# GpSimd weighs a third tile of values and only issues scatters; four expert blocks are gathered; new orders on every engine

## The chip, the cores and the metric

One core of a Trainium2 chip runs the kernel. The metric is the device time of one execution in microseconds (us). The engines are TensorE (PE in the profile), VectorE (DVE), ScalarE (ACT), GpSimd (POOL) and SyncE (SP, which issues transfers). Each runs its own list of instructions in order; semaphores tie the lists together.

## What is computed

A patch projection with LayerNorm, one attention layer with a residual, and one mixture-of-experts layer (16 experts, two per token) with a residual. There are 64 sequences of 10 positions, 640 tokens of width 128, all in fp32:

```python
h = tok(x)                                  # patches @ W + b, LayerNorm, gamma, beta
h = h + attention(layernorm(h))             # 8 heads of 16, softmax(q k / 4 + bias by distance) v, output projection
x2 = layernorm(h)
logits = x2 @ router_w.T                    # 16 experts
top_vals, top_idx = top_k(logits, 2)
weights = softmax(top_vals)
for e in range(16):                         # every expert, weighed with its share of the token
    y = (silu(x2 @ gate_w[e]) * (x2 @ up_w[e])) @ down_w[e]
    h = h + combine[:, e, None] * y
```

## The kernel before

The 640 tokens are five tiles of 128 (t or i, 0 to 4). After the projection and the first LayerNorm come the keys, queries and values of all tiles. Then each tile goes through a chain over all engines. `products` multiplies queries with keys (VectorE for tiles 0 and 1, `multiply` on GpSimd for 2 to 4). `scores` sums the products per head on TensorE (20 passes for a tile, given as two halves of five keys), ScalarE adds the bias (`take_scores`), `scores_T` turns the result, VectorE and ScalarE make the softmax (`minus_max`, `exponent`, `softmax`). `weigh` multiplies the values with the shares: on GpSimd for the first ON_POOL = 2 tiles (L302, shares kept in `pn` in SBUF), on VectorE for the others (shares read from PSUM). `sum_keys` sums the weighed values, `take_heads` moves the sum to SBUF, `logits` gives the router's 16 values and `project` the residual stream in PSUM. From these, VectorE takes mean and variance (`stream_stats`, L753), the two best experts (`route`), the difference of their values (`gaps`), and after `ranks` on TensorE the row of each token in its expert's list (`slots`). `deviation` and `shares` on ScalarE give 1/std and the two weights.

`normalised` writes the normalised token twice into `pay`, for its two experts: on GpSimd for tiles 0 to 3 (L433), on ScalarE with a copy by GpSimd (`twin`) for tile 4. `dispatch` on GpSimd computes the second weight (L442) and scatters the rows of `pay` to `sent` in HBM, two scatters a tile (L449). When all ten scatters have landed (`s_disp`), SyncE fetches the rows of the experts, 112 slots each (`rows_in`, L363).

The first NEAR = 3 experts do not wait for that. Their rows are gathered by TensorE: `place` (L785) sums the slot numbers of those experts, `near_slots` (L792) compares them with a row of numbers in `iota` and gives a one-hot matrix of NEAR x 112 columns per tile, and `gather` (L1040) multiplies the normalised tokens with it, summing over the five tiles in PSUM. `iota` comes from HBM by a transfer that SyncE issues as the sixth of its queue's big ones (L356, semaphore `in_toks`), behind the clearing of `sent` and the four pieces of the expert weights; `near_slots` waits for it.

The blocks then run one after the other: `gate_up` (8 passes, L1137), `silu` on ScalarE, `gated` on VectorE, `down` (4 passes, L1144). From block NEAR on a block starts with `rows_T`, which turns its fetched rows; block 16 is the one overflow block. The results of blocks 0 to 12 are weighed (`result`, L896) and scattered to `ybuf` by GpSimd (L470), whose landing SyncE awaits before it loads `yb`; those of the last four go through `combine` (L1184), a product with a weighed one-hot matrix that sums in PSUM. At the end VectorE adds the two rows of `yb` per token, adds `h2` (the residual stream, L937), and adds the combined sum (L941).

Every engine's list is written out by hand, tile by tile, so an instruction that waits holds up all that stands behind it in its list. The lists are the runs of calls `take_scores(0)` and so on (ScalarE), `minus_max(0)` and so on (VectorE), and `scores(0)` and so on (TensorE).

## Time and profile before

| what | us |
|---|---|
| median of three runs | 94.77 (94.65 to 95.29) |
| the profiled execution | 94.22 |
| span of that execution in the profile | 92.4 |
| busy: TensorE, VectorE, GpSimd, ScalarE | 79.7, 53.9, 49.2, 31.3 |

All times of the trace count from the start of the span. The profile's page gives shares over the whole span; the timeline of an engine gives its instructions in order, with the idle time ahead of one and what ended it; the chain that ended last is followed back from the last instruction to what released each step. A window row gives each engine's busy time in a stretch, in the order PE, PE weight loads, DVE, ACT, POOL, and the granted TensorE clock (1.00 is 2.4 GHz, 0.50 is 1.2 GHz).

### The profile page before, as it was taken

The page shows a single profiled execution, that of the slowest core. Times are in us where ns is not written, and L with a number is a line of the kernel's source. Part 1 is how long each engine was busy: PE and PEld are TensorE (multiplying, and loading weights), DVE is VectorE, ACT ScalarE, POOL GpSimd, SP SyncE. Part 2 cuts the span into 40 slices and gives each one's busy share as a digit, 9 for nine tenths or more (in the row PEclk, how much of TensorE's full clock was granted, in tenths as well). Part 3 has the DMA queues.
Part 4 walks back from the last instruction along what each step waited for, and adds up shares of the span by engine and source line. Part 5 has one row for each costly group of instructions (what it writes and reads, how often), then busy time and mean ns, then how long its engine had stood idle before and what let it go on. Part 6 is the DMA issues. An engine that isn't in the chain of part 4 may idle for free.

```text
span 92.4 us, 1827 instructions
## 1 busy us (share of the span) xinstructions
PE 79.7 (86%) x627; PEld 75.2 (81%) x627; DVE 53.9 (58%) x199; ACT 31.3 (34%) x103; POOL 49.2 (53%) x49
## 2 busy tenths in 40 slices
PE   4999998699999998998696999638999999999900
PEld 4999896389998997997685989427999999999900
DVE  2029989839056878788868828831453876420550
ACT  0600002353335326374376903112344353541100
POOL 7002439009969992687878768006565587720000
PEclk9999999999999999999999589999999999999998
DMA  2871999999999999995101010055617201116305
GB/s 28 261 292 51 417 428 414 411 413 305 275 408 436 426 422 420 405 355 180 39 29 58 7 58 29 29 81 130 148 46 192 72 15 39 38 25 172 112 0 142
DMA packets 7483, 18.03 MB, mean 195 GB/s; under 512 B 1362, under 2 KB 4985, under 8 KB 6962
## 3 DMA queue, kind: packets, MB, share of 16 engines
q1 hardware_dynamic: 6096, 15.61, 47.6%
q0 software_dynamic: 736, 1.22, 4.2%
q10 hardware_dynamic: 642, 1.09, 3.6%
q8 instruction: 5, 0.08, 0.4%
q14 instruction: 4, 0.03, 0.1%
HBM read 10.08 MB, written 8.03 MB: 196 GB/s over the span
## 4 chain that ended last, share of the span: by engine, by line
PE 36%; POOL 16%; issue 15%; DVE 12%; DMA 12%; ACT 3%; SPq 1%; DVEq 1%; POOLq 1%
PE ps L1014 11%; POOL sent L449 7%; PE ps L1137 6%; PE ps L952 4%; DMA yb<-ybuf 4%; POOL pay L433 4%; DMA xs<-sent 3%; POOL ybuf L470 3%; DMA sent<-pay,slot 2%; PE ps L985 2%; DMA ybuf<-ys,xs 2%; PE ps L1144 2%; PE ps L964 2%; POOL rstd L409 2%; DVE xn L687 2%
## 5 line engine op out<-in xcount | busy, mean ns | idle before, releaser
L470 POOL DMA_INDIRECT ybuf<-ys,xs x13 | 13.0, 998 | 10.5 <-DVE ys L896 6.8
L1137 PE MATMUL ps<-xsT,expW 128*128 128x112 f32 x128 | 16.5, 275 | 0.1
L1137 PEld LDWEIGHTS ps<-xsT,expW 128*128 128x128 f32 x128 | 15.4, 192 | 0.4 <-issue 0.4
L449 POOL DMA_INDIRECT sent<-pay,slot x10 | 10.3, 1030 | 4.7 <-issue 4.4
L889 DVE TENSOR_TENSOR hidT<-sg,ps 128x224 f32<-128x224 f32 x17 | 6.6, 387 | 10.4 <-ACT sg L597 10.3
L1014 PE MATMUL ps<-prod,cst 128*80 128x128 f32 x100 | 12.0, 273 | 0.0
L1014 PEld LDWEIGHTS ps<-prod,cst 128*80 128x80 f32 x100 | 11.1, 151 | 0.0
L291 POOL TENSOR_TENSOR prod<-qT,kT 128x1280 f32<-128x1280 f32 x3 | 8.7, 2902 | 4.3 <-ACT qT L498 4.3
L1144 PE MATMUL ps<-expW,hidT 128*112 128x128 f32 x64 | 9.8, 276 | 0.8 <-DVE ys L896 0.7
L597 ACT ACTIVATE sg<-ps 128x224 f32<-128x224 f32 x17 | 6.1, 357 | 13.0 <-PE ps L1137 13.0
L952 PE MATMUL ps<-zeros 128*128 128x128 f32 x54 | 8.4, 323 | 1.6 <-DVE zeros L645 1.3
L952 PEld LDWEIGHTS ps<-zeros 128*128 128x128 f32 x54 | 8.0, 233 | 1.9 <-DVE zeros L645 1.3
L1144 PEld LDWEIGHTS ps<-expW,hidT 128*112 128x112 f32 x64 | 7.9, 177 | 1.3 <-DVE ys L896 0.8
L409 POOL TENSOR_TENSOR rstd<-mve,cst 128x3 f32<-128x3 f32 (+1 forms) x4 | 3.2, 803 | 9.3 <-DVE mve L663 6.8
L1055 PE MATMUL ps<-cst,prodv 128*128 128x128 f32 x50 | 6.3, 273 | 0.0
L433 POOL TENSOR_SCALAR pay<-h,mv,rstd 128x256 f32<-128x256 f32 x4 | 4.9, 1228 | 1.9 <-ACT h L535 1.8
L593 ACT COPY xsT<-ps 128x112 f32<-128x112 f32 x14 | 3.5, 252 | 6.6 <-PE ps L1177 6.6
L1055 PEld LDWEIGHTS ps<-cst,prodv 128*128 128x128 f32 x50 | 5.6, 143 | 0.0
L896 DVE TENSOR_SCALAR ys<-ps,xs 112x128 f32<-112x128 f32 x13 | 4.4, 345 | 1.9 <-DMA xs<-sent 1.3
L1177 PE MATMUL ps<-cst,xs 112*128 112x112 f32 x14 | 3.7, 267 | 2.0 <-DMA xs<-sent 2.0
L302 POOL TENSOR_TENSOR prodv<-v,pn 128x1280 f32<-128x1280 f32 x2 | 4.7, 2369 | 0.9 <-DVE pn L739 0.9
L1040 PE MATMUL ps<-prod,pay 128*128 128x112 f32 (+1 forms) x20 | 5.0, 416 | 0.1
(147 smaller groups left out, 145.3 us busy)
## 6 DMA issues: line engine op xcount, KB each, us to landing
expW<-expert_w_dram SPq DMA_DIRECT2D x4, 1536.0 KB, 26.2
sent<-blank SPq DMA_DIRECT2D x1, 5502.0 KB, 18.9
xs<-sent SPq DMA_DIRECT2D x14, 57.3 KB, 2.1
cst<-table_dram ACTq DMA_DIRECT2D x1, 708.5 KB, 5.7
ybuf<-zeros SPq DMA_DIRECT2D x1, 640.0 KB, 30.8
iota<-toks_dram SPq DMA_DIRECT2D x1, 488.0 KB, 29.8
xw<-first_dram SPq DMA_DIRECT2D x1, 480.0 KB, 3.6
expO<-expert_w_dram SPq DMA_DIRECT2D x1, 384.0 KB
```

Source lines behind the costliest of these rows:

```text
L291: return engine.tensor_tensor(prod[:, i, a * P:b * P].rearrange("p (k r b) -> p k r b", k=b - a, r=2), query.rearrange("p (r b) -> p r b", ...
L409: nc.gpsimd.tensor_tensor(rstd[:, a:b], mve[:, a:b], cst[:, C_HALF + a:C_HALF + b], ALU.pow).then_inc(rstd_ready, 1)
L433: nc.gpsimd.tensor_scalar(pay[:, :, t, 0:D], h2[:, t, :].unsqueeze(1).broadcast_to([P, TOPK, D]), mv[:, t, 0:1], rstd[:, t:t + 1], ALU.sub ...
L449: nc.gpsimd.indirect_dma_start(out=sent, out_offset=bass.IndirectOffsetOnAxis(ap=slot[:, t, j:j + 1], axis=0), in_=pay[:, j, t, :], in_off ...
L470: nc.gpsimd.indirect_dma_start(out=ybuf, out_offset=bass.IndirectOffsetOnAxis(ap=xs[0:SLOTS, e, D:D + 1].bitcast(U32), axis=0), in_=ys[0:S ...
L597: nc.scalar.activation(sg[:, b, :], ps[:, GATE[b], 0:2 * SLOTS], ACT.Silu).then_inc(sg_ready, 1)
L889: nc.vector.tensor_tensor(hidT[:, b, :], sg[:, b, :], ps[:, GATE[b], 2 * SLOTS:4 * SLOTS], ALU.mult).then_inc(hid_ready, 1)
L952: mm(ps[:, bank, 0:P], zeros[:, :], zeros[:, :], start=True, stop=True)
L1014: last = mm(o, cst[:, w:w + S * H], prod[:, i, k * P:(k + 1) * P], start=(k == 0), stop=(k == S - 1))
L1055: last = mm(ps[:, HEADS[i % 2], 0:P], prodv[:, i % 3, k * P:(k + 1) * P], ident, is_transpose=True, start=(k == 0), stop=(k == S - 1))
L1137: last = mm(ps[:, GATE[b], c * SLOTS:(c + 1) * SLOTS], w[:, c * P:(c + 1) * P], xsT[:, r, :], start=True, stop=True)
L1144: last = mm(ps[0:SLOTS, RESULT[r], 0:D], hidT[:, b, c * SLOTS:(c + 1) * SLOTS], w[:, 2 * F + c * D:2 * F + (c + 1) * D], start=(c == 0), s ...
```

## The change

- GpSimd weighs the values of tile 2 too (ON_POOL = 3), after its three `multiply`. It no longer normalises, copies or makes the second weight; after `weigh(2)` it only issues scatters.
- ScalarE normalises all tiles, reading the stream in PSUM and writing both copies at once, and makes the second weight as a fourth step of `shares`.
- Four blocks are gathered instead of three; `near` and the last part of `iota` grow from 336 to 448 columns, and the results of the four have a place each in PSUM.
- `h2` is no longer added by VectorE at the end. TensorE adds it through the identity into the banks of `combine`, between `block_down(2)` and `block_down(3)`; ahead of the blocks it waits for all of `h2`.
- The lists of ScalarE, VectorE and TensorE get new orders. SyncE's list is not in the diff.

The diff, cut to its core:

```diff
-NEAR = 3
+NEAR = 4
...
-        pn = sb("pn", [P, 2, S * H])
+        pn = sb("pn", [P, 3, S * H])
...
-        ON_POOL = 2
+        ON_POOL = 3
...
+        def result_ps(e):
+
+            n, c = (e // 2, e % 2) if e < NEAR else (e % 2, 0)
+            return ps[0:SLOTS, RESULT[n], c * D:(c + 1) * D]
...
-            def normalised(t):
-                pool.wait_ge(ln_ready, t + 1)
-                pool.wait_ge(h2_ready, t + 1)
-                nc.gpsimd.tensor_scalar(pay[:, :, t, 0:D], h2[:, t, :].unsqueeze(1).broadcast_to([P, TOPK, D]),
-                                        mv[:, t, 0:1], rstd[:, t:t + 1], ALU.subtract, ALU.mult).then_inc(x2_pool, 1)
-
-            def twin(t):
-                pool.wait_ge(x2_last, 1)
-                nc.gpsimd.tensor_copy(pay[:, 1, t, 0:D], pay[:, 0, t, 0:D]).then_inc(x2_pool, 1)
-
             def dispatch(t):
+                pool.wait_ge(slot_ready, t + 1)
+                pool.wait_ge(x2_ready, t + 1)
                 pool.wait_ge(w_ready, t + 1)
-                nc.gpsimd.tensor_tensor(pay[:, 1, t, D + 1:D + 2], ed[:, t:t + 1], pay[:, 0, t, D + 1:D + 2],
-                                        ALU.mult).then_inc(w1_made, 1)
-                pool.wait_ge(slot_ready, t + 1)
-                pool.wait_ge(x2_pool, t + 1)
                 for j in range(TOPK):
-                    if j == 1:
-                        pool.wait_ge(w1_made, t + 1)
                     nc.gpsimd.indirect_dma_start(
                         out=sent, out_offset=bass.IndirectOffsetOnAxis(ap=slot[:, t, j:j + 1], axis=0),
                         in_=pay[:, j, t, :], in_offset=None).then_inc(s_disp, 16)
 
             multiply(2)
             multiply(3)
+            multiply(4)
             weigh(0)
             weigh(1)
-            multiply(4)
-            normalised(0)
+            weigh(2)
             pool.wait_ge(s_filled, 16)
-            dispatch(0)
-            for t in range(1, T - 1):
-                normalised(t)
+            for t in range(T):
                 dispatch(t)
-            twin(T - 1)
-            dispatch(T - 1)
...
-                nc.scalar.activation(lnv[:, t:t + 1], mv[:, t, 1:2], ACT.Ln, bias=eps[:, :]).then_inc(al, 1)
-                act.wait_ge(al, 3 * t + 1)
+                ln = mark(nc.scalar.activation(lnv[:, t:t + 1], mv[:, t, 1:2], ACT.Ln, bias=eps[:, :]))
+                shift[t] = mark(nc.scalar.activation(negm[:, t:t + 1], mv[:, t, 0:1], ACT.Copy, scale=-1.0))
+                need(ln)
                 nc.scalar.activation(rstd[:, t:t + 1], lnv[:, t:t + 1], ACT.Exp, scale=-0.5).then_inc(ln_ready, 1)
+
+            def normalised(t):
+
+                act.wait_ge(ln_ready, t + 1)
+                need(shift[t])
+                need(mark(nc.scalar.activation(nmr[:, t:t + 1], negm[:, t:t + 1], ACT.Copy, scale=rstd[:, t:t + 1])))
+                nc.scalar.activation(pay[:, :, t, 0:D], stream_ps(t).unsqueeze(1).broadcast_to([P, TOPK, D]),
+                                     ACT.Identity, bias=nmr[:, t:t + 1], scale=rstd[:, t:t + 1]).then_inc(x2_ready, 1)
...
-                nc.scalar.activation(ed[:, t:t + 1], gap[:, t:t + 1], ACT.Exp,
-                                     scale=rstd[:, t:t + 1]).then_inc(al, 1)
-                act.wait_ge(al, 3 * t + 2)
-                nc.scalar.activation(ed1[:, t:t + 1], ed[:, t:t + 1], ACT.Ln, bias=ones[:, 0:1]).then_inc(al, 1)
-                act.wait_ge(al, 3 * t + 3)
-                nc.scalar.activation(pay[:, 0, t, D + 1:D + 2], ed1[:, t:t + 1], ACT.Exp, scale=-1.0).then_inc(w_ready, 1)
-
-            def last_normalised(t):
-                nc.scalar.activation(negm[:, :], mv[:, t, 0:1], ACT.Copy, scale=-1.0).then_inc(last, 1)
-                act.wait_ge(ln_ready, t + 1)
-                act.wait_ge(last, 1)
-                nc.scalar.activation(nmr[:, :], negm[:, :], ACT.Copy, scale=rstd[:, t:t + 1]).then_inc(last, 1)
-                act.wait_ge(last, 2)
-                nc.scalar.activation(pay[:, 0, t, 0:D], stream_ps(t), ACT.Identity,
-                                     bias=nmr[:, :], scale=rstd[:, t:t + 1]).then_inc(x2_last, 1)
+                need(mark(nc.scalar.activation(ed[:, t:t + 1], gap[:, t:t + 1], ACT.Exp, scale=rstd[:, t:t + 1])))
+                need(mark(nc.scalar.activation(ed1[:, t:t + 1], ed[:, t:t + 1], ACT.Ln, bias=ones[:, 0:1])))
+                need(mark(nc.scalar.activation(pay[:, 0, t, D + 1:D + 2], ed1[:, t:t + 1], ACT.Exp, scale=-1.0)))
+                nc.scalar.activation(pay[:, 1, t, D + 1:D + 2], pay[:, 0, t, D + 1:D + 2], ACT.Copy,
+                                     scale=ed[:, t:t + 1]).then_inc(w_ready, 1)
...
             take_scores(0)
+            take_scores(1)
             exponent(0)
-            take_scores(1)
+            take_scores(2)
             exponent(1)
-            take_scores(2)
             take_residual()
             exponent(2)
+            take_scores(3)
             take_heads(0)
-            take_scores(3)
             exponent(3)
+            residual(0)
+            deviation(0)
             take_heads(1)
-            deviation(0)
-            residual(0)
+            normalised(0)
             shares(0)
             deviation(1)
+            residual(1)
+            take_heads(2)
+            normalised(1)
+            take_scores(4)
             shares(1)
-            residual(1)
-            take_scores(4)
-            take_heads(2)
             exponent(4)
+            residual(2)
             deviation(2)
-            residual(2)
+            take_heads(3)
+            normalised(2)
             shares(2)
-            take_heads(3)
             deviation(3)
-            residual(3)
             take_heads(4)
             shares(3)
+            normalised(3)
             deviation(4)
-            last_normalised(4)
+            normalised(4)
             shares(4)
+            residual(3)
             residual(4)
...
             softmax(1)
             minus_max(2)
             softmax(2)
-            weigh(2)
-            route(0)
             minus_max(3)
             stream_stats(0)
+            route(0)
+            softmax(3)
+            slots(0)
             gaps(0)
-            slots(0)
-            softmax(3)
+            place(0)
+            near_slots(0)
+            stream_stats(1)
             route(1)
-            stream_stats(1)
+            weigh(3)
+            gaps(1)
             slots(1)
-            gaps(1)
-            weigh(3)
-            place(0)
-            place(1)
+            route(2)
             minus_max(4)
-            route(2)
             stream_stats(2)
             softmax(4)
             gaps(2)
-            slots(2)
             weigh(4)
             stream_stats(3)
+            slots(2)
             route(3)
             gaps(3)
+            place(1)
+            place(2)
             slots(3)
-            place(2)
+            route(4)
             stream_stats(4)
-            route(4)
-            near_slots(0)
             slots(4)
+            near_slots(1)
             gaps(4)
-            near_slots(1)
+            near_slots(2)
             place(3)
-            near_slots(2)
             near_slots(3)
             place(4)
             near_slots(4, 0, 1)
...
-                dve.wait_ge(y_ps, e + 1)
-                nc.vector.tensor_scalar(ys[0:SLOTS, e, :], ps[0:SLOTS, RESULT[e % 2], 0:D], xs[0:SLOTS, e, D + 1:D + 2], None,
+                dve.wait_ge(y_ps, e + 1 if e >= NEAR else 2 * (e // 2) + 2)
+                nc.vector.tensor_scalar(ys[0:SLOTS, e, :], result_ps(e), xs[0:SLOTS, e, D + 1:D + 2], None,
...
             gated(2, 2)
+            dve.wait_ge(y_ps, 1)
+            gated(0, 3)
             for e in range(NEAR):
                 result(e)
-            gated(0, NEAR)
-            gated(1, NEAR + 1)
+            gated(1, NEAR)
+            gated(2, NEAR + 1)
...
-            dve.wait_ge(h2_ready, T)
             added = []
             for n, (a, b) in enumerate(HALVES):
                 dve.wait_ge(yb_in[n], 16)
-                need(mark(nc.vector.tensor_tensor(acc[:, a:b, :], yb[:, a:b, 0, :], yb[:, a:b, 1, :], ALU.add)))
-                added.append(mark(nc.vector.tensor_tensor(acc[:, a:b, :], acc[:, a:b, :], h2[:, a:b, :], ALU.add)))
+                added.append(mark(nc.vector.tensor_tensor(acc[:, a:b, :], yb[:, a:b, 0, :], yb[:, a:b, 1, :], ALU.add)))
             for n, (a, b) in enumerate(HALVES):
...
-                if t < T - 1:
-                    pe.wait_ge(x2_pool, t + 1)
-                else:
-                    pe.wait_ge(x2_last, 1)
+                pe.wait_ge(x2_ready, t + 1)
...
+                    pe.wait_ge(x2_ready, i - 1)
...
-            scores(0)
+            scores(0, 0, 5)
+            scores(0, 5, S)
             scores(1, 0, 5)
             scores_T(0)
             scores(1, 5, S)
...
             scores_T(1)
             scores(2, 5, S)
             residual_T()
+            scores(3, 0, 5)
             scores_T(2)
-            scores(3, 0, 5)
+            scores(3, 5, S)
             sum_keys(0)
-            scores(3, 5, S)
+            scores_T(3)
+            project(0)
             logits(0)
-            project(0)
-            scores_T(3)
             sum_keys(1)
             ranks(0)
+            scores(4, 0, 5)
             project(1)
             logits(1)
             counts(0)
-            scores(4, 0, 5)
+            sum_keys(2)
             ranks(1)
             scores(4, 5, S)
-            sum_keys(2)
+            logits(2)
             scores_T(4)
+            project(2)
             counts(1)
-            logits(2)
-            project(2)
             sum_keys(3)
+            gather(0, 0, 1)
+            gather(0, 1, NEAR)
+            project(3)
+            logits(3)
             ranks(2)
-            logits(3)
-            project(3)
+            sum_keys(4)
             counts(2)
-            sum_keys(4)
             ranks(3)
+            keep_clock(3, COMBINED[1])
+            logits(4)
             project(4)
             counts(3)
-            logits(4)
             ranks(4)
-            gather(0, 0, 1)
-            gather(0, 1, NEAR)
+            gather(1, 0, 1)
+            gather(1, 1, NEAR)
+            gather(2, 0, 1)
+            gather(2, 1, NEAR)
+            gather(3, 0, 1)
+            gather(3, 1, NEAR)
             counts(4).then_inc(cnt_ps, 1)
-            for t in range(1, T):
-                last = gather(t, 0, 1)
-                if t == T - 1:
-                    last.then_inc(xg_ps, 1)
-                last = gather(t, 1, NEAR)
-            last.then_inc(xg_ps, 1)
+            gather(4, 0, 1).then_inc(xg_ps, 1)
+            gather(4, 1, NEAR).then_inc(xg_ps, 1)
+            pe.wait_ge(h2_ready, T)
             pe.wait_ge(in_expert, 16 * 4)
...
-            for e in range(NEAR):
+            for e in range(3):
                 block_gate_up(e)
             block_down(0)
+            block_gate_up(3)
             block_down(1)
+            block_down(2)
+            for t in range(T):
+                mm(combined(t), ident, h2[:, t, :], start=t in (HALVES[0][0], HALVES[1][0]), stop=True, skip_group_check=True)
+            block_down(3)
             rows_T(NEAR)
-            block_down(2)
             rows_T(NEAR + 1)
             block_gate_up(NEAR)
```

## Rows read from the trace of the kernel before

**Rows 1.** Page, part 4: the chain that ended last, shares by engine
```profile
PE 36%; POOL 16%; issue 15%; DVE 12%; DMA 12%; ACT 3%; SPq 1%; DVEq 1%; POOLq 1%
```
**Rows 2.** The same chain in order of time: start us, us, what
```profile
56.83 2.31 DMA sent<-pay,slot
...
60.00 2.90 DMA xs<-sent
...
72.78 0.73 issue
```
**Rows 3.** Timeline, TensorE: start us, us, line, operation, count, idle before and releaser
```profile
38.25 1.30 PE L1014 MATMUL ps<-prod,cst 128*80 128x128 f32 x10
...
63.16 1.06 PE L1137 MATMUL ps<-xsT,expW 128*128 128x112 f32 x8
...
67.21 1.05 PE L1137 MATMUL ps<-xsT,expW 128*128 128x112 f32 x8
...
80.08 1.05 PE L1137 MATMUL ps<-xsT,expW 128*128 128x112 f32 x8
...
85.41 2.40 PE L1184 MATMUL ps<-yt,prod 112*128 112x128 f32 x20
```
**Rows 4.** Timeline, VectorE, the tail
```profile
86.95 0.56 DVE L937 TENSOR_TENSOR acc<-acc,h 128x384 f32<-128x384 f32 x1
...
88.22 0.88 DVE L941 TENSOR_TENSOR fin<-acc,ps 128x384 f32<-128x384 f32 x2
```
**Rows 5.** Page, part 5, GpSimd: count | busy us, mean ns | idle before, releaser
```profile
L291 POOL TENSOR_TENSOR prod<-qT,kT 128x1280 f32<-128x1280 f32 x3 | 8.7, 2902 | 4.3 <-ACT qT L498 4.3
...
L302 POOL TENSOR_TENSOR prodv<-v,pn 128x1280 f32<-128x1280 f32 x2 | 4.7, 2369 | 0.9 <-DVE pn L739 0.9
```
**Rows 6.** Timeline, GpSimd: the last tile's first scatter
```profile
55.53 1.00 POOL L449 DMA_INDIRECT sent<-pay,slot  x1 [0.62 <-issue]
```
**Rows 7.** Timeline, SyncE's queue: when `iota` is issued
```profile
12.98 1.24 SPq L356 DMA_DIRECT2D iota<-toks_dram  x1
```
**Rows 8.** Page, part 6, DMA issues: count, KB each, us to landing
```profile
iota<-toks_dram SPq DMA_DIRECT2D x1, 488.0 KB, 29.8
```
**Rows 9.** Timeline, VectorE: the first and the last `near_slots`
```profile
49.35 0.50 DVE L792 TENSOR_TENSOR prod<-iota,pose 128x336 f32<-128x336 f32 x1
...
52.17 0.58 DVE L792 TENSOR_TENSOR prod<-iota,pose 128x112 f32<-128x112 f32 x2
```
**Rows 10.** Windows: each engine's busy time (count), granted TensorE clock, DMA share, GB/s
```profile
37.00:52.80 15.80, 13.57 (x103) 12.71 (x103) 12.79 (x54) 9.39 (x35) 12.25 (x15) 0.93 0.43 155
...
50.50:53.90 3.40, 3.40 (x14) 3.20 (x12) 2.14 (x8) 2.43 (x6) 2.62 (x4) 0.50 0.13 41
53.90:63.00 9.10, 6.28 (x45) 5.21 (x44) 5.45 (x24) 1.32 (x4) 3.18 (x6) 1.00 0.23 50
...
87.90:91.40 3.50, 0.00 (x0) 0.00 (x0) 1.20 (x3) 0.00 (x0) 0.00 (x0) 1.00 0.34 87
91.50:92.40 0.90, 0.00 (x0) 0.00 (x0) 0.00 (x0) 0.00 (x0) 0.00 (x0) 0.50 0.01 3
```
**Rows 11.** Waits, 37 to 60 us: us in total, times, longest
```profile
DVE spick L776 <- PE ps L1076: 1.1, 3, 0.5
...
DVE stats L753 <- PE ps L1069: 0.6, 2, 0.4
```
**Rows 12.** Lines by form, VectorE, 37 to 57 us: busy us, mean ns | idle before
```profile
L792 DVE TENSOR_TENSOR prod<-iota,pose 128x336 f32<-128x336 f32 x4 | 1.9, 494 | 0.0
...
L792 DVE TENSOR_TENSOR prod<-iota,pose 128x112 f32<-128x112 f32 x1 | 0.3, 275 | 0.1
```
**Rows 13.** Timeline, ScalarE, the last tile
```profile
49.70 0.46 ACT L553 ACTIVATE pay<-ps,nmr,rstd 128x128 f32<-128x128 f32 x1
50.68 0.29 ACT L540 ACTIVATE ed<-gap,rstd 128x1 f32<-128x1 f32 x1 [0.53 <-DVE gap L768]
```
**Rows 14.** Lines by form, ScalarE, 15 to 32 us
```profile
L493 ACT COPY xnT<-ps 128x256 f32<-128x256 f32 x3 | 1.0, 375 | 1.8 <-PE ps L981 1.8
```

More of the change, by code:

```diff
@@ L111, in audio_tower @@
         rstd = sb("rstd", [P, T])
-        nmr = sb("nmr", [P, 1])
+        nmr = sb("nmr", [P, T])
         lnv = sb("lnv", [P, T])
-        negm = sb("negm", [P, 1])
+        negm = sb("negm", [P, T])
         eps = sb("eps", [P, 1])
@@ L222, in audio_tower @@
         al = sem("al")
-        last = sem("last")
         stats_ready = sem("stats_ready")
@@ L1177, in rows_T, with combine @@
                 nc.tensor.transpose(ps[:, ROWS_T, 0:SLOTS], xs[0:SLOTS, e, 0:D], cst[0:SLOTS, C_ID:C_ID + SLOTS]).then_inc(xsT_ps, 1)
-            def combine(n, made, first=False):
+            def combine(n, made):
                 pe.wait_ge(yt_ready, made)
@@ L1206, in _ @@
                 if e - 1 >= SENT:
-                    combine(e - 1 - SENT, e - SENT, e - 1 == SENT)
+                    combine(e - 1 - SENT, e - SENT)
             combine(TAIL - 1, TAIL)
```

50 lines of the change are left out of this document (30 added, 20 removed).

## The prediction, made before the changed kernel was run

> **What bounds the kernel now.** I read the shares of the chain first: TensorE carries 36% of it, GpSimd 16%, DMA 12% [rows 1], so no engine bounds the whole. The chain in order of time then shows three stretches. Up to 57 us GpSimd works tile after tile: normalise, weigh, two scatters. The last scatter is issued at 56.83 and lands 2.31 later, at 59.14; the rows that SyncE then fetches land at 62.90 [rows 2]. TensorE starts the first block of fetched rows at 63.16 [rows 3] and from the sixth block on takes one each 1.43 us ((80.08 - 67.21) / 9) [rows 3]. The last two combines end at 87.81 (85.41 + 2.40) [rows 3], and VectorE adds the last terms from 88.22 [rows 4]. So the end is set by the moment when the fetched blocks can start (call it G, 63.16 now), by their number (14 now), and by a short tail.
>
> **The part that costs nothing or gains.** With NEAR = 4 the fetched blocks go from 14 to 13: -1.43 us. GpSimd loses `normalised`, `twin` and the second share and gains `weigh(2)` (2.37 us) [rows 5]; its scatters are then 1.30 us apart [rows 2, 6] and wait only for what ScalarE and VectorE give. At the end one of two additions per half goes (0.56 us for the first) [rows 4], since h2 is added by TensorE into the combine banks before the rows land. `fin` started at 88.22; without the two additions it would start when the second half of `yb` has landed and been added once, or when the last combine's first half is out, some 0.6 us earlier by either. I take -0.6, with bounds 0 and -0.9 (nothing hidden, or both additions).
>
> **The part that costs.** `near_slots` compares against `iota`, so its first line waits for `in_toks`. The `iota` transfer is issued at 12.98 [rows 7], behind the clearing of `sent` and the four weight transfers of the same queue, and lands 29.8 us later [rows 8]: at 42.78. Before, `near_slots(0)` ran at 49.35 [rows 9] and never felt it. The change leaves SyncE's queue as it is (the transfer only grows by a ninth; I add 0.1), but puts `near_slots(0)` right behind `place(0)`, ahead of `stream_stats(1)`, `route(1)`, `weigh(3)` and everything else of tiles 1 to 4. When does VectorE come there? The work ahead of it in the new list was done by 37.0 before; GpSimd now does `multiply(4)` (2.90 us) ahead of `weigh(0)` [rows 5], which can delay tile 0 by at most that. So VectorE arrives at 37 to 40 and stands until 42.9. The delays and gains of all edits ahead of it are covered by this wait; without it they would cost up to 2.9.
>
> Queued behind the waiting instruction: on VectorE the four remaining tiles. TensorE, because `ranks(1)` (which needs `route(1)`) now stands ahead of `scores(4, 5, S)`, `scores_T(4)` and all later sums; it has `sum_keys(2)` to do, which ends near 40, and then nothing until about 44.6. ScalarE, because `deviation(1)` waits for `stream_stats(1)`, with `take_heads(2)` and `take_scores(4)` behind it.
>
> **When VectorE is through.** In 37.0 to 52.8 VectorE executed `route(1)` up to the last `near_slots(4)`: 12.79 us busy in 15.8 [rows 10]. Of the rest 1.1 were waits for TensorE at `slots` and 0.6 at `stream_stats` [rows 11], another 0.5 at `minus_max` and `route`; the remaining 0.8 are the short gaps between instructions. After the wait the same list remains, less `near_slots(0)` (0.49) and wider by 112 columns four times. A compare of 112 columns took 0.275 and one of 336 took 0.494, so 0.11 per 112 columns, 0.44 in all [rows 12]; 448 columns are not in the trace, bounds 0.49 and 0.77 each, and I take 0.60 on that slope. `near_slots(0)` ends at 43.5, and without any wait the list ends at 43.5 + 12.79 + 0.8 - 0.49 + 0.44 = 57.0. Two waits stay: `softmax(4)` behind ScalarE's `shares(1)`, and `route(4)` behind the heads of tile 4, `keep_clock(3)` (six passes) and `logits(4)`, 0.3 each. That gives 57.6 against 52.75 before [rows 9]. The variance of tile 4 stands ahead of `slots(4)` and of all compares but the first, 3.1 earlier, at 54.5.
>
> ScalarE then: a one-element step costs 0.29 to 0.33 [rows 13], so `deviation` with the new negation is 0.72, and `shares` with its fourth step 1.15. `normalised` is one such step and a write of 256 columns from PSUM; 128 columns took 0.46 [rows 13], a copy of 256 columns took 0.38 [rows 14]; bounds 0.46 and 0.92, I take 0.60, so 0.93. From `take_heads(4)`, at 52.85, follow `shares(3)`, `normalised(3)`, `deviation(4)`, `normalised(4)`, `shares(4)`: 1.15 + 0.93 + 0.72 + 0.93 + 1.15 = 4.9, so the last weights are ready at 57.7, 6 us later than before. The first scatter starts 0.73 after what it waits for [rows 2] and the second 1.30 after it; it lands 2.31 later: 57.7 + 4.35 = 62.05, against 59.14. SyncE's queue behind it is unchanged, so G comes 4.02 later as before (63.16 - 59.14): 66.07. TensorE itself is ready by then: gathers until 58.3 (`residual(4)`, for which it now waits too, is out at 58.2), then four blocks at about 1.33 and ten passes for h2 at 0.11, 64.8 or so.
>
> So at full clock the sum is (66.07 - 63.16) - 1.43 - 0.6 = +0.9 us.
>
> **The clock.** TensorE idles from about 40 to 44.6 in this forecast. The trace has two stretches at half clock: 50.5 to 53.9, granted 0.50 (1.2 GHz) although it worked, and the end: after the last matmul the clock was 1.00 in 87.9 to 91.4 and 0.50 after 91.5 [rows 10]. So one idle stretch did end at the lower level, and the one forecast here is the longest in the kernel before its end. Against it, 53.9 to 63.0 kept 1.00 with TensorE busy for 6.28 us of 9.1 [rows 10]; its idle time there is in shorter pieces. At 1.2 GHz `scores(4, 5, S)` (ten passes, 1.30 with its tail at full clock [rows 3]) costs 1.1 more ahead of `scores_T(4)`, and `logits(2)`, `project(2)` about 0.3 more; VectorE, which has run out of `slots(1)`, waits for exactly these. I take +1.4, bounds 0 (clock kept) and +2.4 (the low level lasts through `sum_keys(3)`, another 1.1). Then +2.3 in all.
>
> The rows thus speak both ways. The Trainium skill, "TensorE: Matmul & The Clock Gate", Part 1, says that "the default state is throttled, and activity releases the throttle"; by that sentence the sum would be the one with the clock lost (96.5), by the row of 53.9 to 63.0 alone the one at full clock (95.1).
>
> **The sum against its own execution.** The profiled execution took 94.22 us (span 92.4 and 1.8 around it), 0.55 under the median of the three runs (94.77). 94.22 + 2.3 = 96.5; a typical run is a little above its profile, so I say 96.7.
>
> **The rivals.**
> *Same, the stall without the clock.* The clock stays at 2.4 GHz, because TensorE's last sums slip to 41 or 42, and the sum is +0.9: 95.1. For it: the edits ahead of the wait are uncertain by 2 us. Against: ScalarE and TensorE have nothing else there.
> *Faster, the transfer lands before it is needed.* This is the one mechanism on the other side: all else of the change is a gain. If `iota` landed by 38, VectorE would go on at once, everything behind it would be 5 us earlier less about 1 us of waits for TensorE that come back, and the clock would stay: 95.1 - 4 = 91. It decides at a landing about 0.9 us earlier than 42.9 at full clock (no change then), 2.3 earlier with the clock lost. For it: only that landings vary. Against: `iota` is the sixth transfer of a queue that the change does not touch.
> *Slower still, a second stretch at half clock.* As at 50.5 before, the gathers wait one by one for `near_slots`, TensorE is used thinly there, and the low level reaches into the four blocks ahead of G, where TensorE has 1.3 us to spare. A stretch as long as that one (3.4) loses 1.7 us of work, 0.4 beyond the spare time; one of twice the length loses 3.4, 2.1 beyond it. I take 1.5: 98.2.
>
> **How the numbers follow.** Stall with clock lost 0.58 (96.7, its own range 95.8 to 97.7); stall at full clock 0.22 (95.1); second half-clock stretch 0.12 (98.2); early landing 0.08 (91). The range 94.4 to 98.3 takes in the first three with the bounds of the tail (0 to -0.9) and of the compares, and leaves the early landing out. A measurement of this kernel tells about 1% from no change (93.8 to 95.7): faster 0.08; same, from the full-clock case and the low edge of the first, 0.25; slower 0.67.
>
> **What would show it.** In the changed profile: VectorE idle of 3 to 6 us ahead of the first 448-column compare, ended by the DMA of `iota` at about 42.9; TensorE idle from about 40 to 44.6 and a granted clock of 0.5 behind it; the last `near_slots` compare at 57.5 to 59.5; the last scatter landing at 62 to 63.5 instead of 59.14; 13 fetched blocks at 1.43; `fin` within 0.4 of the last combine. I am wrong if the compare of tile 0 runs before 41, or if VectorE reaches the last compare by 55: then the work behind the wait was overlapped better than its list allows here.

## The result, and the profile after the change

The changed kernel takes 101.28 us (median of four runs, 100.17 to 102.80) against 94.81 for the kernel before: 1.0635 times as long, 95% interval 1.0536 to 1.0734. The prediction said 96.7 and at most 98.3. The direction was right; the loss is 6.5 us instead of 1.9. The profiled execution took 102.80, the highest of the four, at a mean granted clock of 0.921 where the other three had 0.931, 0.948 and 0.949, so its trace shows more time at the low clock than a typical execution spends there.

The page, part 4 (the chain that ended last: shares by engine, then by line and tile), which answers [rows 1]:

```profile
DMA 42%; PE 27%; DVE 9%; issue 7%; SPq 5%; POOL 2%; ACTq 1%; DVEq 1%; ACT 1%; POOLq 0%
DMA iota<-toks_dram 29%; PE ps L1041 7%; DMA cst<-table_dram 6%; PE ps L1144 4%; SPq L356 4%; DMA ybuf<-ys,xs 4%; PE ps L1057 3%; DMA yb<-ybuf 3%; PE ps L1151 3%; POOL ybuf L454 2%; PE ps L1018 2%; PE ps L1078 2%; DVE prod L797 1%; DVE hidT L893 1%; PE ps L1205 1%
```

GpSimd, 16% of the chain before, is down to 2%. One transfer, `iota`, now carries 29% of it. The same chain in order of time (start us, us, what) shows the place, and part 6 of the page (count, KB each, us from issue to landing) the transfer, which answers [rows 8]:

```profile
13.47 29.56 DMA iota<-toks_dram
...
43.05 0.63 DVE prod L797
```

```profile
iota<-toks_dram SPq DMA_DIRECT2D x1, 544.0 KB, 29.6
```

Nothing about the transfer has changed but its size: issued 13.47 (12.98 before), landed 43.03. What changed is who wants it and when. The timeline of VectorE (start us, us, line, operation, count; in brackets the idle time ahead and what ended it); L797 is the compare of `near_slots`, as in [rows 9], and L941 and L945 are the last additions, as in [rows 4]:

```profile
35.11 1.24 DVE L768 TENSOR_TENSOR oh<-cst,topi 128x32 f32<-128x32 f32 x1
...
37.51 0.17 DVE L790 TENSOR_REDUCE pose<-spick 128x4 f32<-128x16 f32 x1
43.05 0.63 DVE L797 TENSOR_TENSOR prod<-iota,pose 128x448 f32<-128x448 f32 x1 [5.37 <-DMA iota<-toks_dram]
...
48.29 0.18 DVE L765 MAX8 top<-ps 128x8 f32<-128x16 f32 x1 [1.75 <-PE ps L1065]
...
54.40 0.30 DVE L758 BATCH_NORM_STATS2 stats<-ps 128x6 f32<-128x128 f32 x1 [2.08 <-PE ps L1071]
...
61.62 0.69 DVE L797 TENSOR_TENSOR prod<-iota,pose 128x112 f32<-128x112 f32 x2
...
95.94 1.03 DVE L941 TENSOR_TENSOR acc<-yb 128x384 f32<-128x384 f32 x2 [3.89 <-DMA yb<-ybuf]
96.89 0.88 DVE L945 TENSOR_TENSOR fin<-acc,ps 128x384 f32<-128x384 f32 x2
```

VectorE has tile 0's slot numbers at 37.68 and stands 5.37 us for `iota`. After that it has two more long waits, 1.75 and 2.08, and now for TensorE. The last compare ends at 62.3, where it ended at 52.75 before [rows 9]. The timeline of TensorE, with the rows that answer [rows 3] (L1144 is `gate_up`, L1151 `down`, L1041 the gathers, L1186 the turning of fetched rows):

```profile
38.82 1.29 PE L1057 MATMUL ps<-cst,prodv 128*128 128x128 f32 x10
...
44.73 0.64 PE L1078 MATMUL ps<-oh,cst 128*128 128x32 f32 x2 [4.62 <-DVE oh L768]
45.18 2.40 PE L1018 MATMUL ps<-prod,cst 128*80 128x128 f32 x10
...
60.15 4.12 PE L1041 MATMUL ps<-prod,pay 128*128 128x112 f32 x12 [1.26 <-DVE prod L797]
...
65.31 2.90 PE L1144 MATMUL ps<-xsT,expW 128*128 128x112 f32 x24
...
70.57 0.66 PE L1151 MATMUL ps<-expW,hidT 128*112 128x128 f32 x4 [0.60 <-DVE hidT L893]
...
73.23 0.32 PE L1186 MATMUL ps<-cst,xs 112*128 112x112 f32 x1 [0.34 <-ACT xsT L593]
73.38 1.06 PE L1144 MATMUL ps<-xsT,expW 128*128 128x112 f32 x8
```

TensorE stands 4.62 us for tile 1's one-hot matrix; the ten passes of `scores`, 1.30 before [rows 3], then take 2.40. The first block of fetched rows starts at 73.38 (G, before 63.16). The windows (start:end, length, busy time of PE, PE weight loads, DVE, ACT, POOL with counts, granted clock, DMA share, GB/s), which answer [rows 10]:

```profile
42.00:44.00 2.00, 0.00 (x0) 0.00 (x0) 0.91 (x3) 0.00 (x0) 0.23 (x1) 1.00 0.67 217
...
44.00:54.20 10.20, 9.47 (x42) 8.98 (x43) 6.08 (x22) 6.17 (x25) 1.92 (x2) 0.50 0.05 16
61.00:64.50 3.50, 3.50 (x12) 2.59 (x11) 1.21 (x4) 2.19 (x6) 2.37 (x3) 0.51 0.11 38
```

The granted clock falls to 0.50 (1.2 GHz) at 44.0, shortly before the idle time ends, and stays there for 10.2 us, though TensorE is shown busy for 9.47 of them; a second stretch at 0.5 covers the gathers at 61.0 to 64.5. An execution of span 98.3 that spends 10.2 us at 0.50 and the rest at 1.00 has a mean clock of 0.948 (1 - 5.1 / 98.3). Two of the four have just such means (0.948 over 98.3, 0.949 over 99.6); no trace of them is kept, but beside the first stretch they had no room for a second.

### The profile page after: what moved, and what is told of

It reads as the page before. It is cut to its first block, busy times and chain, and to the rows that moved or that the text cites. A ratio compares the mean times of both kernels' runs of the same rounds, so it can differ in the third digit from the quotient of the medians.

```text
span 101.0 us, 1861 instructions
## 1 busy us (share of the span) xinstructions
PE 86.2 (85%) x642; PEld 80.7 (80%) x642; DVE 52.4 (52%) x196; ACT 35.5 (35%) x119; POOL 45.0 (45%) x40
## 4 chain that ended last, share of the span: by engine, by line
DMA 42%; PE 27%; DVE 9%; issue 7%; SPq 5%; POOL 2%; ACTq 1%; DVEq 1%; ACT 1%; POOLq 0%
DMA iota<-toks_dram 29%; PE ps L1041 7%; DMA cst<-table_dram 6%; PE ps L1144 4%; SPq L356 4%; DMA ybuf<-ys,xs 4%; PE ps L1057 3%; DMA yb<-ybuf 3%; PE ps L1151 3%; POOL ybuf L454 2%; PE ps L1018 2%; PE ps L1078 2%; DVE prod L797 1%; DVE hidT L893 1%; PE ps L1205 1%
## 5 line engine op out<-in xcount | busy, mean ns | idle before, releaser
L1144 PE MATMUL ps<-xsT,expW 128*128 128x112 f32 x128 | 16.5, 275 | 0.0
L1144 PEld LDWEIGHTS ps<-xsT,expW 128*128 128x128 f32 x128 | 15.5, 192 | 0.4 <-issue 0.4
L1018 PE MATMUL ps<-prod,cst 128*80 128x128 f32 x100 | 13.0, 288 | 0.0
L956 PE MATMUL ps<-zeros 128*128 128x128 f32 x60 | 9.4, 320 | 1.6 <-DVE zeros L650 1.3
L1151 PE MATMUL ps<-expW,hidT 128*112 128x128 f32 x64 | 9.8, 275 | 0.6 <-DVE hidT L893 0.6
L1151 PEld LDWEIGHTS ps<-expW,hidT 128*112 128x112 f32 x64 | 7.9, 177 | 0.9 <-issue 0.8
L1041 PE MATMUL ps<-prod,pay 128*128 128x112 f32 (+1 forms) x20 | 7.0, 509 | 1.3 <-DVE prod L797 1.3
L1057 PE MATMUL ps<-cst,prodv 128*128 128x128 f32 x50 | 7.6, 306 | 0.0
L299 POOL TENSOR_TENSOR prodv<-v,pn 128x1280 f32<-128x1280 f32 x3 | 7.0, 2362 | 0.0
L1057 PEld LDWEIGHTS ps<-cst,prodv 128*128 128x128 f32 x50 | 6.7, 166 | 0.1
L1078 PE MATMUL ps<-oh,cst 128*128 128x32 f32 x10 | 2.2, 309 | 5.3 <-DVE oh L768 5.2
L1078 PEld LDWEIGHTS ps<-oh,cst 128*128 128x128 f32 x10 | 1.7, 213 | 5.9 <-DVE oh L768 5.8
L797 DVE TENSOR_TENSOR prod<-iota,pose 128x448 f32<-128x448 f32 (+2 forms) x6 | 3.2, 543 | 5.6 <-DMA iota<-toks_dram 5.4
L1041 PEld LDWEIGHTS ps<-prod,pay 128*128 128x128 f32 x20 | 4.1, 272 | 2.0 <-issue 1.8
## 6 DMA issues: line engine op xcount, KB each, us to landing
iota<-toks_dram SPq DMA_DIRECT2D x1, 544.0 KB, 29.6
```

The costliest lines, as they stand in the source:

```text
L299: return engine.tensor_tensor(prodv[:, i % 3, :].rearrange("p (n d) -> p n d", d=DH), v[:, :].rearrange("p (n d) -> p n d", d=DH), weights ...
L956: mm(ps[:, bank, 0:P], zeros[:, :], zeros[:, :], start=True, stop=True)
L1018: last = mm(o, cst[:, w:w + S * H], prod[:, i, k * P:(k + 1) * P], start=(k == 0), stop=(k == S - 1))
L1041: return mm(near_rows(a, b), pay[:, 0, t, 0:D], near[:, t, a * SLOTS:b * SLOTS], start=(t == 0), stop=(t == T - 1))
L1057: last = mm(ps[:, HEADS[i % 2], 0:P], prodv[:, i % 3, k * P:(k + 1) * P], ident, is_transpose=True, start=(k == 0), stop=(k == S - 1))
L1144: last = mm(ps[:, GATE[b], c * SLOTS:(c + 1) * SLOTS], w[:, c * P:(c + 1) * P], xsT[:, r, :], start=True, stop=True)
```

## The experiments

The theory to test was that of the prediction, in two parts: the early compare waits for a late transfer, and the idle time that this makes on TensorE costs clock on top. The rivals: the change itself (ScalarE normalising, GpSimd weighing a third tile, four gathers, wider compares) is what is slow; or the wait alone is, and the clock is a side show.

**The transfer earlier (e1).** In SyncE's list `iota` goes ahead of the four weight transfers. Nothing else moves.

```diff
+            sp.dma_start(iota[:, :], toks.partition_broadcast(P)).then_inc(in_toks, 16)
             for g in range(0, E, 4):
                 sp.dma_start(expW[:, g * WROW:(g + 4) * WROW],
                              expert_w[:, g * WROW:(g + 4) * WROW]).then_inc(in_expert, 16)
-            sp.dma_start(iota[:, :], toks.partition_broadcast(P)).then_inc(in_toks, 16)
```

> The changed kernel with one edit: SyncE issues the iota transfer ahead of the four weight transfers instead of behind them, so it should land near 28 us. Theory S (the wait for iota, and the clock lost behind it, is the whole loss): the compare of tile 0 runs at about 38 without waiting and the time falls to 90 to 92, under the kernel before. Rival W (the moved work itself, GpSimd's third weighing and ScalarE's longer list, is what costs): the wait goes but the time stays over 95.

Measured: 91.65 (91.31 to 94.03), 0.9645 [0.9535, 0.9755] of the kernel before. `iota` now lands 19.0 us after its issue at 9.08, and VectorE's compare starts at 37.56 with no wait. VectorE's compare and last addition, then TensorE's gathers and blocks, then the window of the first low stretch above:

```profile
37.56 0.63 DVE L797 TENSOR_TENSOR prod<-iota,pose 128x448 f32<-128x448 f32 x1
...
85.41 0.88 DVE L945 TENSOR_TENSOR fin<-acc,ps 128x384 f32<-128x384 f32 x2
```

```profile
50.83 2.60 PE L1041 MATMUL ps<-prod,pay 128*128 128x112 f32 x12 [1.26 <-DVE prod L797]
...
54.32 2.90 PE L1144 MATMUL ps<-xsT,expW 128*128 128x112 f32 x24
...
62.38 1.06 PE L1144 MATMUL ps<-xsT,expW 128*128 128x112 f32 x8
```

```profile
44.00:54.20 10.20, 8.83 (x63) 7.51 (x61) 7.73 (x31) 8.60 (x30) 6.44 (x8) 1.00 0.15 50
```

The whole loss is gone and the rest of the change is a gain of 3.6%. The 10.2 us that were at 0.50 are now at 1.00, with TensorE busy for less of them (8.83); it is some 5 us further on in its list there. So the change without the wait is no loss; the wait, and what follows from it, is all of it.

**The compare later (e2).** The transfer stays where it was; `near_slots(0)` goes back behind the other tiles.

```diff
             place(0)
-            near_slots(0)
             stream_stats(1)
...
             stream_stats(4)
+            near_slots(0)
             slots(4)
...
-            gather(0, 0, 1)
-            gather(0, 1, NEAR)
             project(3)
...
             ranks(4)
+            gather(0, 0, 1)
+            gather(0, 1, NEAR)
```

> The changed kernel with the transfers as they are, but near_slots(0) moved back behind stream_stats(4) and gather(0) behind ranks(4). Theory S: no wait for iota, time 90 to 93 (one compare of 0.6 us and one gather of 0.75 come back into the last stretch). Rival W: over 95, as in the run with the early transfer. If this one is over 95 and the early transfer is not, it is not the wait but where the first compare and gather stand.

Measured: 91.41 (91.14 to 92.77), 0.961 [0.9507, 0.9712]. VectorE's compare of tile 0, with no wait ahead of it:

```profile
49.38 0.61 DVE L797 TENSOR_TENSOR prod<-iota,pose 128x448 f32<-128x448 f32 x1
```

Two ways of taking the wait away, with nothing in common, give the same time. It is the wait and not something that the earlier transfer does on the side.

**The wait kept, the clock held (e4).** Twenty-two products of the kernel's own filler (`keep_clock`), two passes over zeros each, stand ahead of `ranks(1)` in TensorE's list, where it would idle.

```diff
             sum_keys(2)
+            keep_clock(22)
             ranks(1)
```

> The changed kernel with 22 matmuls on zeros (44 passes, about 4.8 us at full clock) ahead of ranks(1), where TensorE idles from 40.1 to 44.7. The stall of VectorE stays. If the lost clock is the larger part of what my sum missed, the granted clock stays at 1.00 through 44 to 54 and the time falls to 95 to 97; if the stall itself is what counts, the time stays at 100 to 101.

Measured: 97.22 (96.10 to 97.79), 1.0251 [1.0155, 1.0348]. VectorE, TensorE, SyncE's queue at the fetch of rows, and the windows:

```profile
42.75 0.63 DVE L797 TENSOR_TENSOR prod<-iota,pose 128x448 f32<-128x448 f32 x1 [5.21 <-DMA iota<-toks_dram]
...
46.55 0.18 DVE L765 MAX8 top<-ps 128x8 f32<-128x16 f32 x1 [0.31 <-PE ps L1065]
...
50.26 0.29 DVE L758 BATCH_NORM_STATS2 stats<-ps 128x6 f32<-128x128 f32 x1
...
57.30 0.70 DVE L797 TENSOR_TENSOR prod<-iota,pose 128x112 f32<-128x112 f32 x2
```

```profile
39.80 5.08 PE L956 MATMUL ps<-zeros 128*128 128x128 f32 x44
...
59.32 2.90 PE L1145 MATMUL ps<-xsT,expW 128*128 128x112 f32 x24
...
67.38 1.06 PE L1145 MATMUL ps<-xsT,expW 128*128 128x112 f32 x8
```

```profile
61.53 0.33 SPq L365 DMA_DIRECT2D xs<-sent  x1
```

```profile
40.00:44.60 4.60, 4.60 (x43) 4.60 (x42) 1.75 (x8) 0.77 (x5) 1.78 (x2) 1.00 0.74 251
44.60:55.00 10.40, 9.62 (x82) 9.02 (x80) 8.48 (x38) 8.31 (x34) 4.06 (x5) 1.00 0.09 28
```

The wait is there (5.21) and the clock of this execution is 1.00 throughout. The two later waits, 1.75 and 2.08 in the changed kernel, are 0.31 and none. This splits the loss. The wait alone is e4 against e1, run on one chip against the same runs of the kernel before: 1.0251 - 0.9645 = 0.0606, 5.7 us of 94.8. The clock is the changed kernel against e4: 1.0635 - 1.0251 = 0.0384, 3.6 us. By the intervals of the ratios each part is good to about 1.4 us either way. The traces agree. The last compare ends at 53.00 in e1 (52.30 + 0.70), at 58.00 in e4 and at 62.31 in the changed kernel; the last step is 4.0 once the 0.30 is taken off by which e4's compare of tile 0 came earlier. (G goes 62.38, 67.38, 73.38; its last step has the second stretch of the profiled execution in it.) Two other executions of e4 had a mean clock of 0.982, and the filler holds `ranks(1)` up by 0.3 us (it starts at 44.71, its one-hot matrix is done at 44.38), so 3.6 is rather low and 5.7 rather high. "The wait alone" falls as a rival as well: it leaves more than a third of the loss.

**The wait put into the kernel before (e5).** `place(0)` and `near_slots(0)` go ahead of `route(1)`, nothing else of the change.

```diff
             softmax(3)
+            place(0)
+            near_slots(0)
             route(1)
...
-            place(0)
             place(1)
...
-            near_slots(0)
             slots(4)
```

> The kernel before with one edit: place(0) and near_slots(0) stand right behind softmax(3), ahead of route(1), so VectorE waits for iota from about 37 to 42.9 as in the changed kernel; nothing else of the change is there. Theory S: 98 to 101, the same kind of loss (a stall of 5.5 us and a low clock behind it). Rival W: within 1 us of 94.8, since the waiting time is made good by work that was waiting anyway.

Measured: 100.66 (98.91 to 102.07), 1.0474 [1.0334, 1.0613]. VectorE's wait and the window behind it:

```profile
42.60 0.51 DVE L792 TENSOR_TENSOR prod<-iota,pose 128x336 f32<-128x336 f32 x1 [5.80 <-DMA iota<-toks_dram]
```

```profile
39.90:53.50 13.60, 9.73 (x46) 9.73 (x47) 5.76 (x24) 4.11 (x17) 5.35 (x6) 0.50 0.27 88
```

One moved compare costs the old kernel 4.7%, with the same two signs: a wait of 5.8 and 13.6 us at 0.50 (in the highest of the four executions, 102.07). This is the same cause made from the other side.

**The transfer earlier by one place only (e6).** `iota` goes ahead of the fourth weight transfer instead of behind it.

```diff
             for g in range(0, E, 4):
+                if g == 12:
+                    sp.dma_start(iota[:, :], toks.partition_broadcast(P)).then_inc(in_toks, 16)
                 sp.dma_start(expW[:, g * WROW:(g + 4) * WROW],
                              expert_w[:, g * WROW:(g + 4) * WROW]).then_inc(in_expert, 16)
-            sp.dma_start(iota[:, :], toks.partition_broadcast(P)).then_inc(in_toks, 16)
```

> The changed kernel with the iota transfer ahead of the fourth weight transfer, so it should land near 39, 1.4 us after VectorE reaches the first compare at 37.6. If the loss is the stall plus a clock that is only lost in a long idle stretch, this costs 1 to 1.5 us over the run with no wait (92.5 to 93.2) and the clock stays at 1.00. If any stall brings the low clock, 95 or more.

Measured: 92.59 (92.05 to 94.16), 0.9839 [0.9769, 0.9910]. VectorE:

```profile
39.71 0.63 DVE L798 TENSOR_TENSOR prod<-iota,pose 128x448 f32<-128x448 f32 x1 [1.97 <-DMA iota<-toks_dram]
```

The compare starts 3.3 us earlier than in the changed kernel, and the loss is gone: with a wait of 1.97 the mean granted clock of the execution is 0.999. The cost is not in proportion to the wait: of 5.37 us of wait, the last 3.4 cost 8 points (1.0635 - 0.9839), the first 2 cost about two (0.9839 against 0.9645, on another chip).

**The early transfer in the kernel before (e3, and again e10)**, to see whether it is a gain of its own. The edit is that of the first experiment.

> The kernel before with the iota transfer issued ahead of the four weight transfers and nothing else. It never waited for iota (first compare at 49.35, landing at 42.78), so theory S expects no change: 94.3 to 95.4. If an early transfer is worth time by itself (rival E: it is the transfer order that made the other run fast, not the wait), it falls to 93 or less.

> The kernel before with the early iota transfer once more, in more rounds: it came out 1.8% slower although its trace is the same up to the first fetched block (62.90 against 63.16) and only a stretch at half clock in the blocks (63.5 to 66.9) was different. Theory S: that stretch is not made by the transfer, so the ratio is within 1% of the kernel before. If the transfer's place costs something by itself: 1 to 2% slower again.

Measured: first 95.37 against 94.17, 1.0183 [1.0075, 1.0291], a loss that no theory had; then, with more executions on another chip, 93.68 against 94.56, 0.9966 [0.9853, 1.0079]. The traces agree up to G within 0.24 us (62.90 and 62.66). The same two windows of the first and of the second:

```profile
49.90:53.20 3.30, 3.30 (x13) 3.15 (x14) 2.58 (x10) 2.52 (x7) 2.63 (x4) 0.50 0.08 25
63.60:66.80 3.20, 3.20 (x18) 3.20 (x17) 0.62 (x2) 0.86 (x3) 2.25 (x3) 0.50 0.76 155
```

```profile
49.90:53.20 3.30, 3.30 (x13) 3.16 (x14) 2.57 (x10) 2.53 (x7) 2.62 (x3) 0.54 0.08 25
63.60:66.80 3.20, 3.20 (x30) 3.08 (x28) 1.10 (x4) 1.47 (x5) 2.10 (x3) 1.00 0.72 156
```

The first profile has a stretch at 0.50 in the fetched blocks, the second has none there, with the same instructions ahead of it. Why it falls in one and not the other stays open. The early transfer by itself is worth nothing that can be measured, so the gain of 3.6% belongs to the change.

**The third tile's values back on VectorE (e8)**, with the early transfer.

```diff
-        ON_POOL = 3
+        ON_POOL = 2
...
             weigh(1)
-            weigh(2)
             pool.wait_ge(s_filled, 16)
...
             softmax(2)
+            weigh(2)
             minus_max(3)
```

> The changed kernel with the early transfer and weigh(2) given back to VectorE (ON_POOL = 2), behind softmax(2). It tells what the third weighing on GpSimd is worth once nothing waits for iota. VectorE gets 1.5 us more ahead of route(0), but the one-hot of tile 0, which waits 1.0 us for GpSimd's weigh(2) to end, would no longer do so: 91.3 to 92.5, within 1 us of the run with the early transfer. If the third weighing on GpSimd carries the gain: over 93.

Measured: 91.80 (90.93 to 92.84), 0.9808 [0.9713, 0.9904], beside 91.65 with GpSimd weighing (e1). VectorE's one-hot matrix of tile 0, used further down:

```profile
34.57 0.19 DVE L767 TENSOR_TENSOR oh<-cst,topi 128x32 f32<-128x32 f32 x1
```

G comes 1.08 earlier (61.30), but the medians can't be told apart, and the two were measured on different chips. What gives the change its name, the third weighing on GpSimd, brings nothing that these runs show.

**Filler in the kernel before (e11)**, against its stretch at half clock at 50.5 to 53.9 [rows 10].

```diff
             ranks(2)
+            keep_clock(5)
             logits(3)
...
             logits(4)
+            keep_clock(3)
             ranks(4)
```

> The kernel before with matmuls on zeros in TensorE's two idle spots ahead of its stretch at half clock (5 ahead of logits(3), 3 ahead of ranks(4)). If a low clock costs only where TensorE sets the end of a stage, this gives 0 to 0.5 us (the first fetched block waits for its rows, not for TensorE), though the granted clock stays at 1.00 in 50 to 54 and the last gather ends 1 to 1.6 us earlier. If the clock is worth as much here as in the changed kernel: 1.5 us or more.

Measured: 96.49 (95.73 to 97.49) against 94.56 (92.09 to 97.18), 1.0323 [1.0193, 1.0452]: slower, where either no change or a gain was expected, a miss. How much slower these runs leave wide open. TensorE and the windows:

```profile
53.71 2.90 PE L1139 MATMUL ps<-xsT,expW 128*128 128x112 f32 x24
...
61.25 0.45 PE L1179 MATMUL ps<-cst,xs 112*128 112x112 f32 x1 [3.40 <-DMA xs<-sent]
```

```profile
50.00:54.00 4.00, 3.70 (x25) 3.26 (x24) 2.98 (x13) 2.43 (x6) 3.22 (x4) 1.00 0.10 34
...
60.30:67.00 6.70, 5.61 (x25) 5.34 (x26) 1.35 (x4) 1.15 (x5) 2.85 (x3) 0.50 0.64 127
```

The filler did what it was for: 50.0 to 54.0 is at 1.00 and the gathered blocks start at 53.71. But the fetched rows come no earlier, so TensorE now idles 3.40 us in one piece ahead of them, and the clock falls there, for 6.7 us of fetched blocks that set the end. The idle time was moved to a worse place: G is 63.02 (63.16 before), but `fin` starts at 89.80 (88.22 before). In the changed kernel the fourth gathered block and `h2` fill just this gap.

**On from the early transfer: the path of the gathered blocks (e7, e9).** The trace of e1 shows G set by TensorE and not by the rows (below). So `near_slots(1)` moves ahead of `route(4)`, `near_slots(2)` ahead of `gaps(4)`, and `over_rows` behind the gathered blocks' `gated`, with the early transfer kept:

```diff
             slots(3)
+            near_slots(1)
             route(4)
...
             slots(4)
-            near_slots(1)
+            near_slots(2)
             gaps(4)
-            near_slots(2)
...
             gated(1, 1)
-            over_rows()
             gated(2, 2)
             dve.wait_ge(y_ps, 1)
             gated(0, 3)
+            over_rows()
```

> The changed kernel with the early transfer, near_slots(1) ahead of route(4) (VectorE idles 0.56 us there) and over_rows behind the gating of the four near blocks (down(2) waits 0.6 us for it). With no wait for iota the fetched blocks start when TensorE is through with the four near blocks, not when the rows land; so both edits should count in full: the first fetched block 1.2 to 1.8 us earlier, time 89.6 to 90.5. If the landing of the rows sets it after all: 91 or more.

Measured: 90.12 (89.41 to 90.87), 0.9546 [0.9456, 0.9635]. Then also the first turning of fetched rows ahead of the last near block's `down`:

```diff
+            rows_T(NEAR)
             block_down(3)
-            rows_T(NEAR)
             rows_T(NEAR + 1)
```

> The run with the new places for near_slots(1) and over_rows, and rows_T(4) ahead of block_down(3) instead of behind it, so that ScalarE copies the turned rows while TensorE does the last near block (0.35 us of TensorE's time were spent waiting for that copy). The fetched blocks should start 0.4 to 0.5 us earlier: 89.4 to 90.0, the fastest of all. If rows_T(4) there has to wait for its landing: 90.1 or more.

Measured: 90.26 (89.58 to 90.49) against 94.56, 0.9677 [0.9613, 0.9741]. TensorE of the former and of the latter, then VectorE of the latter:

```profile
54.25 2.90 PE L1144 MATMUL ps<-xsT,expW 128*128 128x112 f32 x24
...
61.49 1.06 PE L1144 MATMUL ps<-xsT,expW 128*128 128x112 f32 x8
```

```profile
53.52 2.90 PE L1144 MATMUL ps<-xsT,expW 128*128 128x112 f32 x24
...
60.32 1.06 PE L1144 MATMUL ps<-xsT,expW 128*128 128x112 f32 x8
```

```profile
82.73 1.04 DVE L941 TENSOR_TENSOR acc<-yb 128x384 f32<-128x384 f32 x2 [3.73 <-DMA yb<-ybuf]
```

The stretch from the first gathered block to G goes from 8.06 (e1) to 7.24 and 6.80. In e7 G is 0.89 earlier than in e1, where 1.2 to 1.8 were expected, but its compare of tile 0 came 0.61 later (38.17 against 37.56), so 1.50 was gained on the way. The second step is worth 0.44 of that stretch; the rest of the 1.17 by which G comes earlier was there before the first gathered block, which the edit does not touch. The medians are no lower for it (90.26 against 90.12, on two chips), and at the end VectorE waits 3.73 for `yb`, as it does 3.39 in e1. Both versions beat both kernels. Their medians are 1.4 to 1.5 us below e1's, but e1 ran on another chip; how much of that the reordering brings, these runs do not settle.

## Why the prediction was right in direction and short in size

**Right: the wait.** VectorE came at 37.68 (forecast 37 to 40), the transfer landed at 43.03 (42.9), TensorE idled from 40.1 to 44.73 (40 to 44.6). The 448-column compare took 0.63 (0.60).

One delay ahead of the wait was not named one by one. Tile 0's one-hot matrix took 1.24 us, where the median of the five is 0.19, and ends at 36.35; GpSimd's third `weigh` ends at 36.30:

```profile
29.28 7.02 POOL L299 TENSOR_TENSOR prodv<-v,pn 128x1280 f32<-128x1280 f32 x3
```

The Trainium skill, "SBUF — State Buffer", section "SBUF: two separate sides", says that an instruction of VectorE with two inputs in SBUF and one of GpSimd that reads SBUF take a shared pair of ports as an exclusive lock, and that the one which comes second is blocked until the other is through. The trace agrees: the end follows GpSimd's end by 0.05, and with that `weigh` back on VectorE (e8) the same instruction takes 0.19. As forecast, the wait for `iota` covered this delay.

**Right: the terms at full clock that lie behind G.** From G to the last addition it was 25.06 before (88.22 - 63.16, [rows 3, 4]); with one block less (-1.43) and the shorter tail (-0.6) it should be 23.03. e1 has 85.41 - 62.38 = 23.03. That it fits to the hundredth is luck: the same stretch is 22.81 in e4 and 23.51 in the changed kernel.

**Right: the price of the early landing.** The one rival on the other side was priced at 91 and held for unlikely; made to happen, it measured 91.65 and, by the later compare, 91.41. As the prediction said, it is the landing of `iota` that decides.

**Wrong, first: "TensorE itself is ready by then ... 64.8 or so".** I took G from the landing of the rows, 66.07, and gave TensorE 1.3 us to spare. With the clock held (e4) SyncE issues the first fetch at 61.53, so the last scatter had landed by then (forecast 62.05), but G was 67.38: TensorE sets it. The gathered blocks started at 59.32, 1.0 after the 58.3 of the forecast, and took 8.06 to G where I had 6.5 (four at 1.33 and ten passes at 0.11). Two hand-overs were missing from that sum: `down` of the third block waits 0.60 for a `gated` that stands behind `over_rows` in VectorE's list, and behind the last `down` come the turning of the first fetched rows, its copy on ScalarE, and a second turning that waits 0.34 for that copy. e7, with `over_rows` later, has 7.24, and e9, with the turning earlier as well, 6.80. So the wait cost 5.7 us by the ratios, where 95.1 less 91 says 4.1. There was also no slack ahead of G, so every further delay on TensorE counted in full.

**Wrong, second and larger: the term for the clock, "+1.4, bounds 0 and +2.4".** It measured 3.6 us by the ratios and 4.0 by the last compare. The part that the term named was right: VectorE waits 1.75 for `logits(2)` where e4, at full clock, waits 0.31, so 1.44. What failed is where the low level ends. The +1.4 let it end ahead of `sum_keys(3)`, the bound of +2.4 right behind it. It lasted to 54.2, through `sum_keys(3)` and then the gather of tile 0, which the new list has ahead of `project(3)`, and `project(3)` itself; for these VectorE waits 2.08 at `stream_stats(3)`, where e4 does not wait at all.

The second stretch, at 61.0 to 64.5, I had as a rival with 0.12. The profiled execution has it, on top of the first: its twelve gathers took 4.12 instead of 2.60 (e1), 1.5 us more, and this execution is 1.5 above the median. But the executions at 100.17 and 101.46 had no room for it, and their loss is nearly as large. So it is not needed for the median; what brings it in one execution and not in the next is open.

The two misses make up the number. From the forecast's own ladder 91, 95.1, 96.7 to the measured 91.65, 97.22, 101.28: the base +0.65, the wait +1.47, the clock +2.46, together 4.58 = 101.28 - 96.7 (the last of the three medians is from another set of runs than the other two). The upper end of the range, 98.3, had no room for either miss.

The prediction set the sentence of the Trainium skill on the clock ("TensorE: Matmul & The Clock Gate", Part 1) beside the row of 53.9 to 63.0 [rows 10], which kept 1.00 at thin use, and gave most of the chance to the clock lost. The runs agree with the sentence where the level is lost and kept: one long piece without matmuls lost it (4.62 us, 3.40 in e11), and filler in that piece kept it (e4). How long the level then stayed low, 10.2 us with TensorE shown busy for 9.47, the forecast had too short.

## What to carry to other kernels

When an instruction moves up in a list that runs in order, look up the landing of every transfer that it waits for, not only of the work it depends on; here a 0.5 MB transfer behind four weight loads was 5.4 us late, and one line in SyncE's list turned a loss of 6% into a gain of 4%. Price a long idle stretch of TensorE twice, once for the wait and once for the clock behind it, and let the second price run on past the first few passes: here the larger part of it, 2.08 of 3.52 us, lay behind passes that the forecast's +1.4 had left out. Before filling idle time, ask where the next engine to wait will stand: the filler in the kernel before only moved the idle time to where it cost more.

## What the runs showed of the hardware that was not expected

- The clock stayed at 0.50 for 10.2 us with TensorE shown busy for 9.47 of them, and for 13.6 us with 9.73 (the wait put into the kernel before). In e1 the same 10.2 us of the span were at 1.00 with TensorE busy for 8.83. A busy row of TensorE does not say that the clock comes back.
- An idle time of TensorE of 3.40 us ended at 0.50, and the level lasted over 6.7 us of fetched blocks, with TensorE shown busy for 5.61 (60.3 to 67.0 in e11). In the changed kernel it was still 1.00 in the 42.0 to 44.0 of an idle time that had begun at 40.1.
- The same kernel, with the same instructions ahead, had a stretch at 0.50 at 63.6 to 66.8 in one profile and none in another, with measured times 1.8% above and 0.3% below the kernel before. In the changed kernel two executions at 100.17 and 101.46 spent 10.2 us at the low level by their mean clock, the profiled one 16.0.
- The same 544 KB landed 29.6 us after its issue behind the four weight transfers and 19.0 us after it ahead of them, though issued only 4.4 us earlier: it landed 15.0 us earlier (28.1 against 43.03).
